# A four-head row maximum, a reordered last maximum, a variance reduced instead of added, and a bias added one turn later

### What is the reference?

```python
def _layernorm(x, axis=-1, eps=1e-05):
    m = jnp.mean(x, axis=axis, keepdims=True)
    v = jnp.var(x, axis=axis, keepdims=True)
    return (x - m) / jnp.sqrt(v + eps)

# self attention, 16 heads of 32, B, L, S, G, D = 8, 512, 512, 64, 512
W_ep = jnp.einsum('bhgd,bhge->bhde', rq, rk)
scores = jnp.einsum('bhld,bhde,bhke->bhlk', q, W_ep, k) * scale
attn = jax.nn.softmax(scores, axis=-1)
out = jnp.einsum('bhlk,bhkd->bhld', attn, v)
...
return out @ Wo + bo

# context attention, 77 keys
score = jnp.einsum('bhqd,bhkd->bhqk', q, k) / jnp.sqrt(jnp.float32(d_k))
attn = jax.nn.softmax(score, axis=-1)
out = jnp.einsum('bhqk,bhkd->bhqd', attn, v)
return out @ Wo.T + bo
```

### What does the change do?

The two first maxima of a step (m0, m1) become one: four matmuls into att_st and one reduce over 128x2048, inside projection k after two of its matmuls; m0 had stood between nm and k, m1 inside k. Score group s0 of the next step then also waits for that reduce. The last maximum (m7) moves behind the router's product on TensorE, right ahead of s3; on VectorE it stands ahead of the router product's low half wherever the two are neighbours. In the layer norms the mean and variance get a third column that holds EPS, and the addition of EPS is a reduce over two elements. Context attention's bias of turn b is added after group 0 of turn b + 1, not after group 3 of turn b.

```diff
-        dve.tensor_scalar(self.var[:], self.mv[:, :, 1], EPS, None, ALU.add).then_inc(self.s_var, 1)
+        dve.tensor_reduce(self.var[:], self.mv[:, :, 1:3], AX, ALU.add).then_inc(self.s_var, 1)
...
-    K_AT, Q_AT, AV_AT = 6, 4, 8
+    K_AT, Q_AT, AV_AT = 2, 5, 8
+    WIDE_MAX = "wide"
...
-    SUM = [("j", "sum", -1, {}), ("m", 1, 7)]
-    TAIL = [("j", "bs", -1, {}), ("j", "bo", -1, {}), ("j", "nm", 1, {}), ("m", 2, 0), ("j", "k", 3, {K_AT: (2, 1)})]
+    SUM = [("j", "sum", -1, {})]
+    S3 = [("m", 1, 7), ("s", 3)]
+    TAIL = [("j", "bs", -1, {}), ("j", "bo", -1, {}), ("j", "nm", 1, {}), ("j", "k", 3, {K_AT: (2, WIDE_MAX)})]
...
+                if k == 0 and 0 < here(turn) * C + i < QUADS - 1:
+                    pe.wait_ge(s_max, n * N_MAX + N_MAX + 2)
...
+                if m == WIDE_MAX:
+                    wait_some(pe, s_exp, n * T - T)
+                    for j in range(HG):
+                        last = pe.matmul(st_ps[:, j, :], QT[0][c][heads(j), 0:P], KT[0][c][heads(j), :],
+                                         start=True, stop=True)
+                    last.then_inc(s_sn, 2)
+                    return
...
+                if m == WIDE_MAX:
+                    dve.tensor_reduce(MX[c % 2][:, 0, 0:TOP:DH], st_ps[:], AX, ALU.max, negate=True).then_inc(s_max, 2)
+                    return
...
-                for token in order(turn, i):
+                todo = order(turn, i)
+                for at, token in enumerate(todo[1:]):
+                    if token[0] == "m" and token[2] == 7 and todo[at][0] == "j" and todo[at][1][0] == "e":
+                        todo[at], todo[at + 1] = token, todo[at]
+                for token in todo:
...
-                if c == 3:
-                    pool.wait_ge(s_xr, b * 16 + 16)
-                    pool.tensor_tensor(XR[:], XR[:], BO[:].unsqueeze(1).broadcast_to([P, T, D]),
-                                       ALU.add).then_inc(s_bo, 1)
+                if c == 0 and not (isinstance(b, int) and b == 0):
+                    bias_added(b - 1)
+                if c == 3 and isinstance(b, int) and b == B - 1:
+                    bias_added(b)
```

More of the change, by code:

```diff
@@ L548, in __init__ @@
         self.stats = ps.sb("ln_stats", [P, T, 6])
-        self.mv = ps.sb("ln_mv", [P, T, 2])
+        self.mv = ps.sb("ln_mv", [P, T, 3])
         self.var = ps.sb("ln_var", [P, T])
@@ L556, in pool_setup @@
         pool.memset(self.power[:], -0.5).then_inc(self.s_power, 1)
-        pool.wait_ge(self.s_power, 1)
+        pool.memset(self.mv[:, :, 2:3], EPS).then_inc(self.s_power, 1)
+        pool.wait_ge(self.s_power, 2)
     def pool_power(self, pool, b):
@@ L576, in aggregate @@
         me.join(dve)
+        dve.wait_ge(self.s_power, 2)
         me.inc(dve.memset(self.var[:], 0.0))
         for t in range(T):
-            me.inc(dve.bn_aggr(self.mv[:, t, :], self.stats[:, t, :]))
+            me.inc(dve.bn_aggr(self.mv[:, t, 0:2], self.stats[:, t, :]))
         me.join(dve)
-        dve.tensor_scalar(self.var[:], self.mv[:, :, 1], EPS, None, ALU.add).then_inc(self.s_var, 1)
+        dve.tensor_reduce(self.var[:], self.mv[:, :, 1:3], AX, ALU.add).then_inc(self.s_var, 1)
     def scale(self, dve, b, me):
@@ L603, in attention_pass @@
     QUADS = B * C
-    K_AT, Q_AT, AV_AT = 6, 4, 8
+    K_AT, Q_AT, AV_AT = 2, 5, 8
+    WIDE_MAX = "wide"
     HEAD = [("s", 0), ("m", 1, 2)]
-    AV = [("j", "av", -1, {AV_AT: (1, 3)}), ("m", 1, 4)]
-    Q = [("j", "q", 3, {Q_AT: (1, 5)}), ("m", 1, 6)]
-    SUM = [("j", "sum", -1, {}), ("m", 1, 7)]
-    TAIL = [("j", "bs", -1, {}), ("j", "bo", -1, {}), ("j", "nm", 1, {}), ("m", 2, 0), ("j", "k", 3, {K_AT: (2, 1)})]
+    AV = [("j", "av", -1, {AV_AT: (1, 3)})]
+    S1 = [("m", 1, 4), ("s", 1)]
+    Q = [("j", "q", 3, {Q_AT: (1, 5)})]
+    S2 = [("m", 1, 6), ("s", 2)]
+    SUM = [("j", "sum", -1, {})]
+    S3 = [("m", 1, 7), ("s", 3)]
+    TAIL = [("j", "bs", -1, {}), ("j", "bo", -1, {}), ("j", "nm", 1, {}), ("j", "k", 3, {K_AT: (2, WIDE_MAX)})]
     def own(kind, c, ahead=0):
@@ L614, in attention_pass @@
     ORDER = [
[L615 to L622, removed]
+        lambda i: HEAD + AV + S1 + [("norm", 1, 1), own("v", 0)] + Q + S2 + [own("v", 1), own("x", 0, 1)] + SUM +
+        [own("v", 2), own("x", 1, 1), ("j", "e", i + 2, {})] + S3 + [own("v", 3), own("x", 2, 1)] + TAIL,
+        lambda i: HEAD + AV + [own("x", 3, 1)] + S1 + [own("f", 0, 1)] + Q + [own("f", 1, 1)] + S2 + SUM +
+        [own("f", 2, 1), own("f", 3, 1), ("j", "e", i + 2, {})] + S3 + TAIL,
+        lambda i: HEAD + AV + [("stat", 0)] + S1 + Q + [("stat", 1)] + S2 + SUM + [("j", "e", i + 2, {})] + S3 + TAIL,
+        lambda i: HEAD + [("aggregate",)] + AV + S1[:1] + [("shift",)] + S1[1:] + [("norm", 0, 2)] + Q + S2 + SUM +
+        [("j", "e", i + 2, {})] + S3 + TAIL,
     ]
-    LAST_STEP = HEAD + AV + [("out", 0), ("s", 1), ("out", 1), ("s", 2)] + SUM + [("out", 2), ("s", 3), ("out", 3)] + TAIL
+    LAST_STEP = HEAD + AV + [("out", 0)] + S1 + [("out", 1)] + S2 + SUM + [("out", 2)] + S3 + [("out", 3)] + TAIL
     RELATIVE = ("av", "q", "sum", "bs", "bo", "nm", "k")
@@ L940, in for_maximum @@
                 n, c = turn * C + rel, rel % C
-                if m == 0:
+                if m in (0, WIDE_MAX):
                     pe.wait_ge(taken["e"], n + 1)
                     pe.wait_ge(taken["k"], n + 1)
+                if m == WIDE_MAX:
[5 more added lines that the diff above has]
+                    return
                 wait_some(pe, s_max, n * N_MAX + m)
@@ L1131, in maximum @@
                 n, c = turn * C + rel, rel % C
-                dve.wait_ge(s_sn, n * N_MAX + m + 1)
-                if m == 0:
+                dve.wait_ge(s_sn, n * N_MAX + (2 if m == WIDE_MAX else m + 1))
+                if m in (0, WIDE_MAX):
                     wait_some(dve, made["nm"], n - 1)
+                if m == WIDE_MAX:
+                    dve.tensor_reduce(MX[c % 2][:, 0, 0:TOP:DH], st_ps[:], AX, ALU.max, negate=True).then_inc(s_max, 2)
+                    return
                 dve.tensor_reduce(MX[c % 2][:, m // 2, 2 * DH * (m % 2):2 * DH * (m % 2) + DH + 1:DH], sn_ps[:], AX, ALU.max,
@@ L2023, in ahead, with bias_added @@
                 pool.wait_ge(s_pool, 1)
+            def bias_added(b):
+                pool.wait_ge(s_xr, b * 16 + 16)
+                pool.tensor_tensor(XR[:], XR[:], BO[:].unsqueeze(1).broadcast_to([P, T, D]),
+                                   ALU.add).then_inc(s_bo, 1)
             def group(b, c):
```

### What does the profiler show before the change?

The page is one execution under the profiler, slowest core; times in us unless marked ns, Lnnn a source line. Parts: engine busy times, 40 slices in busy tenths (PEclk is TensorE's granted clock), DMA queues, the critical chain, the costliest instruction groups (busy, mean ns, idle before and its releaser), DMA issues. The chain is left out here.

```text
span 2585.2 us, 40732 instructions
## 1 busy us (share of the span) xinstructions
PE 2362.0 (91%) x16307; PEld 1554.4 (60%) x16348; DVE 1443.2 (56%) x1747; ACT 1060.5 (41%) x1228; POOL 608.7 (24%) x208
## 2 busy tenths in 40 slices
PE   8899999999999987899999878898878999999989
PEld 6655554555555543444444346676656888888867
DVE  7665646556565545777777567878544222222235
ACT  5444445444454442555554534444423221121223
POOL 0045546455464651000000013323210000000000
PEclk9899999999999988999999989999879999999999
DMA  9410101101010103111111131212322000000046
GB/s 298 178 40 12 49 10 48 43 11 47 10 48 11 56 15 123 34 50 49 49 53 38 38 112 44 83 56 87 106 85 82 33 32 26 22 32 32 17 156 218
DMA packets 102015, 163.73 MB, mean 63 GB/s; under 512 B 16997, under 2 KB 39525, under 8 KB 99103
## 3 DMA queue, kind: packets, MB, share of 16 engines
q1 hardware_dynamic: 95918, 150.82, 17.6%
q10 hardware_dynamic: 6000, 11.54, 1.2%
HBM read 112.63 MB, written 49.71 MB: 63 GB/s over the span
## 5 line engine op out<-in xcount | busy, mean ns | idle before, releaser
L1135 DVE TENSOR_REDUCE att_mx<-att_sn 128x2 f32<-128x1024 f32 x256 | 313.6, 1225 | 168.4 <-PE att_sn L947 166.0
L1047 ACT ACTIVATE att_num<-att_st 128x2048 f32<-128x2048 f32 x128 | 240.5, 1879 | 149.8 <-PE att_st L935 93.3
L860 POOL TENSOR_TENSOR att_es<-att_es,att_num 128x2048 f32<-128x2048 f32 x64 | 294.8, 4606 | 15.0 <-ACT att_num L1047 8.8
L856 POOL TENSOR_TENSOR att_es<-att_num 128x2048 f32<-128x2048 f32 x32 | 145.8, 4557 | 375.8 <-PE att_pj L917 366.4
L2508 ACT ACTIVATE rec_ga<-rec_g,rec_bg 128x512 f32<-128x512 f32 x84 | 57.1, 687 | 307.8 <-PE rec_g L2409 307.8
L2409 PE MATMUL rec_g<-weights_a_h,row_weights_h 128*128 128x512 f32 x384 | 152.9, 398 | 13.6 <-ACT rec_ga L2508 11.1
L2409 PE MATMUL rec_g<-weights_a_l,row_weights_h 128*128 128x512 f32 x384 | 151.7, 395 | 0.0
L2409 PE MATMUL rec_g<-weights_a_h,row_weights_l 128*128 128x512 f32 x384 | 151.5, 395 | 0.0
L947 PE MATMUL att_sn<-att_kh,att_qh 32*128 32x512 f32 x512 | 127.3, 493 | 22.7 <-DVE att_mx L1135 22.7
L1708 DVE TENSOR_TENSOR ffn_hs<-ffn_h,ffn_fb 128x1024 f32<-128x1024 f32 x64 | 78.1, 1220 | 117.5 <-PE ffn_h L1454 108.9
L561 POOL TENSOR_TENSOR ffn_ln_rstd<-ffn_ln_var,ffn_ln_power 128x4 f32<-128x4 f32 x8 | 22.0, 2755 | 484.0 <-DVE ffn_ln_var L582 484.0
(11 more groups left out here) (399 smaller groups left out, 5699.3 us busy)
## 6 DMA issues: line engine op xcount, KB each, us to landing
rows<-in_x SPq DMA_DIRECT2D x16, 1024.0 KB, 5.5
rows<-x SPq DMA_DIRECT2D x16, 1024.0 KB, 5.2
rows_b<-in_fside_BxSxS SPq DMA_DIRECT2D x8, 1024.0 KB, 7.9
heads<-att_o SPq DMA_DIRECT2D x32, 256.0 KB, 2.3
weights_b_l<-heads SPq DMA_DIRECT2D x8, 1024.0 KB, 5.2
x<-ffn_xr SPq DMA_DIRECT2D x32, 256.0 KB, 2.1
xat_xr<-x SPq DMA_DIRECT2D x8, 1024.0 KB, 5.1
out_x<-x SPq DMA_DIRECT2D x8, 1024.0 KB, 8.8
```

The source lines that it names most:

```text
L856: pool.tensor_tensor(ES[:], E[0][:], E[1][:], ALU.add).then_inc(s_sum, 1)
L860: pool.tensor_tensor(ES[:], ES[:], E[k][:], ALU.add).then_inc(s_sum, 1)
L1047: act.activation(E[k][:], st_ps[:], ACT.Exp, scale=SCALE).then_inc(s_exp, 1)
L1135: dve.tensor_reduce(MX[c % 2][:, m // 2, 2 * DH * (m % 2):2 * DH * (m % 2) + DH + 1:DH], sn_ps[:], AX, ALU.max, negate=True).then_inc(s_ma ...
```

### What were the times without the change?

| what | before |
|---|---|
| median of 3 runs | 2588.45 us (2578.31 to 2589.29) |
| profiled execution | 2587.03 us |
| its span | 2585.2 us |
| PE busy | 2362.0 us (91%) |
| DVE busy | 1443.2 us (56%) |
| ACT busy | 1060.5 us (41%) |
| POOL busy | 608.7 us (24%) |
| row maxima (L1135, DVE) | 256 reduces, 313.6 us, 1225 ns each |
| their products (L947, PE) | 512 matmuls, 127.3 us |

### What was predicted before the run?

TensorE was taken to set the pace in both changed stages, the gain being its waits for VectorE. Variance 8, bias 7 and maxima 2 us made 17 us less: 2571 us, range 2554 to 2590 us.

### What happened to the run time?

Change in run time: -0.59%.

| what | before | after |
|---|---|---|
| median | 2587.15 us (4 runs) | 2570.07 us (4 runs, 2567.4 to 2573.63) |
| ratio | | 0.9941, 95% interval 0.9915 to 0.9968 |
| profiled execution, its span | 2587.03 us, 2585.2 us | 2573.63 us, 2571.8 us |
| DVE busy | 1443.2 us | 1390.0 us |

The change made the kernel 17 us faster, 0.6%. Two spacings show where: a step of self attention is the time from the first transpose of one nm to that of the next, a turn of context attention the time between GpSimd's products (xat_pr) for the same group in one image and the next. From one image to the next both repeat to some hundredths of a microsecond wherever the granted clock is the same, so they resolve what medians with an interval of half a per cent can't.

A forecast was written before the change was run, and what follows sets the result against it.

The forecast's parts named there:

- the gain of the variance: Self attention: EPS addition held by GpSimd's sum, the reduce not; TensorE's 1.4 us wait goes in six images, 8 us less.
- the maxima: Self attention, 32 steps: moving m0 and m7 brings gains and delays near zero together; put down as 2 us less.
- The bias: Context attention: a turn later, GpSimd's bias leaves the four scalings; 1.2 us per turn, 6 turns, 7 us less.
- The wait of 0.62 us: Context attention: example of TensorE's small waits behind VectorE, beside the estimate of 1.2 us per turn.
- the first two (m0 and m1, made one reduce): Self attention, before k: taking m0 away hardly moves k, which was waiting for att_o anyway (0.24 us).
- the longer reduce: Self attention, inside k: about 2 x 1.2 us, ending about with k's last matmul; s0 may wait up to 0.2 us.
- the gain put down for the last maximum (m7): Self attention, first two steps of an image: m7 next to s3 saves one change between kinds of work, about 0.4 us.
- the later reduce: Self attention, last two steps of an image: m7's reduce delays router's low half, att_o and k by about 0.4 us.

### Why was the prediction right in its sum and wrong in two of its terms?

The forecast was 2571 us and the time 2570.07 us. That is closer than its steps deserve, and by luck: the gain of the variance was put 5.5 us too low, and the maxima, put down as 2 us less, cost about 5 us.

The main cause of the measured outcome is the variance. Before, EPS was added to 128x4 numbers on VectorE while GpSimd summed numerators (128x2048, 4.6 us an instruction), and the addition ended only when GpSimd's instruction did: 2.75 us, against 0.17 us in the first image, where GpSimd was idle. TensorE waited 1.4 to 1.6 us behind it in the fourth step of six images. As a reduce over two elements it takes 0.16 us beside the same running sum, and with this part alone the kernel took 2571.5 us against 2585.7 us (ratio 0.9944, 0.9906 to 0.9982). With the addition left as it was and GpSimd's sums cut into halves, it took 0.85 us (1.41 us in image 0), until the running half ended, and the fourth steps lost their wait as well. The Trainium skill's page "SBUF — State Buffer", section "Who interferes with whom", says that VectorE and GpSimd take a shared pair of ports exclusively, for a whole instruction, that tensor_scalar can be among the operations that need it, and that tensor_reduce on trn2 never does; these traces agree on which operation is held, with 2.75 us and 0.16 us; the ports themselves they don't show.

**The size of that term.** The prediction took the wait that it saw, 1.4 us in six steps, 8 us in all. The six fourth steps got 13.5 us shorter with the variance alone. Four of them gave 1.5 us each, as foreseen; images 0 and 1 gave 4.7 and 2.9 us, since in the kernel before the granted clock fell from 1.00 to 0.5 (2.4 to 1.2 GHz) right after the wait, for about 7 and 3.5 us. The step that failed was to read one fourth step, that of image 3, and to take the wait for the whole cost: the row of image 2 or 3 shows the wait alone, and the lengths of all six, 25.8, 24.2 and four times 22.7 us, would have shown the rest. Over four kernels in which whole sums hold the addition, 7 of 24 fourth steps have such a drop, and none of 24 over four kernels in which it is not held, or takes 1.41 us at most.

**The bias.** The prediction was that context attention's four scalings would be free of GpSimd's bias of 4.7 us, and that TensorE, which has other work, would get 1.2 us per turn of it, 7 us in all. The scalings fell from 8.09 to 3.85 us and the turn from 45.65 to 44.42 us, and with the bias alone the turn took 44.43 us. The mechanism and the size were right: five of the seven turns give 1.2 us each in the traces before and after, and over all kernels the stage is 6.6 us shorter in the mean. The wait of 0.62 us that the forecast had seen is two thirds of what TensorE's waits lost in a turn (4.34 to 3.41 us); the 1.2 us itself was an estimate that no row gave.

**The maxima.** The prediction expected 2 us less from the maxima together. With them the 28 steps took 733.05 us, with the variance alone 728.13 us, so they cost 4.9 us. For the first two (m0 and m1, made one reduce) it was right that projection k, the work behind them, would hardly start sooner, as k waits for the divided output that VectorE writes (att_o), and that the next scores (s0) would hardly be held by the longer reduce. With that part alone the kernel had a ratio of 1.0006; k started 0.15 us sooner in the first and fourth steps of an image, and s0 kept its distance to k to 0.02 us.

The step that failed was the gain put down for the last maximum (m7). Its products stood ahead of the router's product on TensorE and now stand behind it, next to the scores. One change less between kinds of matmul was to give 0.4 us in the first two steps of an image, and the later reduce to cost 0.4 us in the last two. The cost came, 0.3 us in the third and 0.4 us in the fourth step, but hardly any gain did. Against the changed kernel without the new order, the second step got 0.2 us longer as well and the first stayed; with the new order alone the first step was 0.1 us shorter and the second 0.2 us longer. Without the new order the changed kernel took 2562.9 us, and its 28 steps 6.3 us less.

The traces show what costs in the third and fourth steps. m7's products now stand behind the router's, so m7's reduce (515.97 to 517.20 us in one step) is still running on VectorE when ScalarE has made the high half of the router's product (516.36 us; it is stored as a high and a low half). VectorE makes the low half only when that reduce ends, and TensorE then stands 0.39 us for it. This wait is there in the second step too, but the same edit moved other work in that step, and no run separates the two, nor VectorE's order from TensorE's.

**What stays open.** The new order alone had a median of 2578 us, 8 us below the kernel before, with no drop of the clock in image 0 and 1 and fewer in the last image. It also made TensorE's wait behind the held addition shorter, 1.13 us for 1.40 us in five of six images. Together with the other parts it showed no such gain. Whether the shorter wait kept the clock up, or only where it fell, no run isolated. So the share of the variance's 13.5 us that is the clock's, 4.6 us, is no fixed price either: it belongs to the drops of this one trace.

### What carries over to other kernels?

A tiny VectorE instruction that takes 2.75 us in some places and 0.17 us in others is waiting, though the profile counts it as busy: look for a GpSimd instruction that ends at the same moment, and write the operation in a form that isn't held, or cut GpSimd's instruction up. Sum a stall's cost from the lengths of all steps that have it, not from one wait, as the clock can fall behind it. Move a reduce behind another engine's result only where the work that frees TensorE's banks doesn't queue behind it.

### What did the runs show of the hardware that was not expected?

**The clock fell after a wait of only 1.4 to 1.7 us**, in one case in a stretch in which TensorE was busy for 8.91 of 10.50 us, and not every time. Which images have it moved from kernel to kernel. In the three kernels in which TensorE waits 1.40 to 1.67 us in all six it is images 0 and 1, 3 and 4, or 0, 1 and 2. In the kernel with the new order alone, where it waits 1.36 us once and 1.13 us five times, it is none. After such a drop TensorE's matmuls follow each other at 0.43 us, not 0.23 us, as here in the kernel that has only the bias a turn later, after a wait that ended at 531.01 us:

```profile
531.01 0.50 PE L947 MATMUL att_sn<-att_kh,att_qh 32*128 32x512 f32 x2 [1.41 <-DVE att_mx L1135]
...
532.89 0.63 PE L888 MATMUL att_pj<-att_xtl,weights_a_h 128*128 128x512 f32 x1
533.32 0.63 PE L888 MATMUL att_pj<-att_xth,weights_a_l 128*128 128x512 f32 x1
533.75 0.63 PE L888 MATMUL att_pj<-att_xth,weights_a_h 128*128 128x512 f32 x1
```

**A VectorE instruction with two operands in SBUF is held too.** In the first image the shift of the layer norm (128x4, two such operands, 0.15 us elsewhere) came while a GpSimd sum ran. Before:

```profile
137.49 4.58 POOL L856 TENSOR_TENSOR att_es<-att_num 128x2048 f32<-128x2048 f32 x1
138.84 3.24 DVE L1154 SCALAR_TENSOR_TENSOR att_shift<-att_ln_mv,att_ln_rstd 128x4 f32<-128x4 f32 x1
```

and with GpSimd's sums in halves:

```profile
137.45 2.38 POOL L856 TENSOR_TENSOR att_es<-att_num 128x1024 f32<-128x1024 f32 x1
138.81 1.04 DVE L1156 SCALAR_TENSOR_TENSOR att_shift<-att_ln_mv,att_ln_rstd 128x4 f32<-128x4 f32 x1
```

Each ends within 0.02 us of the GpSimd instruction. The change left this one as it was (3.24 us in the kernel after), and it cost more than its size suggests. In the kernel before, TensorE stood for the maximum behind it:

```profile
143.28 0.50 PE L947 MATMUL att_sn<-att_kh,att_qh 32*128 32x512 f32 x2 [1.74 <-DVE att_mx L1135]
```

The granted clock then was 0.50 for about 3.5 us. With the sums in halves this wait and this drop are gone, and image 0's first step takes 33.02 us, not 36.08 us; in the changed kernel it still takes 35.99 us. Halves cost GpSimd little, 622.5 us of busy time over the kernel against 608.7 us.
